# A two-layer graph convolution with mixture-of-experts: root products in one block, a table of one row per node, residual rows kept on chip

**Profiler page.** How to read it: one execution, slowest core, us unless ns; L and a number is a source line. 1 busy time by engine, 2 the same in 40 slices (tenths; PEclk the granted TensorE clock), 3 DMA queues, 4 the chain that set the end, 5 groups by cost and what they waited for, 6 DMA issues and landing times.

```text
span 1074.9 us, 12539 instructions
## 1 busy us (share of the span) xinstructions
PE 770.3 (72%) x2358; PEld 358.0 (33%) x2358; DVE 716.1 (67%) x1429; ACT 270.3 (25%) x436; POOL 636.2 (59%) x627
## 2 busy tenths in 40 slices
PE   0248258888887867762049999889788886975987
PEld 0144114333333423321024444334333333432443
DVE  4759957777778777752475765665757474745977
ACT  0274242332132312001012222131221212222331
POOL 5650366556564666554777777777777777770013
PEclk9979579999999988977569999998898989897989
DMA  5840666667766677567678787787878878774397
GB/s 135 296 118 1 231 181 191 197 207 214 226 196 182 201 232 198 158 221 247 180 202 254 243 276 253 245 258 230 295 223 263 244 237 260 229 245 166 124 374 294
DMA packets 116090, 234.48 MB, mean 218 GB/s; under 512 B 53647, under 2 KB 58131, under 8 KB 112557
## 3 DMA queue, kind: packets, MB, share of 16 engines
q0 software_dynamic: 46304, 149.99, 45.9%
q1 hardware_dynamic: 54346, 38.56, 12.1%
q10 hardware_dynamic: 15394, 45.40, 11.4%
HBM read 199.01 MB, written 40.31 MB: 223 GB/s over the span
## 4 chain that ended last, share of the span: by engine, by line
PE 24%; DMA 21%; DVE 20%; issue 15%; POOL 11%; ACT 3%; POOLq 2%; DVEq 1%; SPq 0%; ACTq 0%; PEld 0%
DMA mem<-tab,ic 17%; POOL mem L885 10%; PE pp L1244 6%; PE prow L1160 3%; PE pp L1578 3%; PE pp L1195 3%; DVE weights L952 3%; DVE acc L941 2%; PE pp L1213 2%; PE pl L1175 2%; PE prow L1145 2%; DVE mem L1444 2%; DVE mem L609 1%; PE prow L1131 1%; POOLq L882 1%
## 5 line engine op out<-in xcount | busy, mean ns | idle before, releaser
L885 POOL DMA_INDIRECT mem<-tab,ic x524 | 555.8, 1061 | 262.6 <-issue 162.6
L1005 DVE TENSOR_TENSOR acc<-acc,mem 128x512 f32<-128x512 f32 x338 | 225.3, 693 | 166.3 <-SPq L845 153.8
L1195 PE MATMUL pp<-weights,xnT 128*128 128x512 f32 x320 | 157.3, 637 | 0.0
L941 DVE TENSOR_TENSOR acc<-acc,pp 128x1024 f32<-128x1024 f32 x90 | 109.7, 1219 | 68.5 <-PE pp L1244 66.7
L1213 PE MATMUL pp<-weights,mem 128*128 128x512 f32 x320 | 142.4, 592 | 0.0
L1244 PE MATMUL pp<-weights,LT 128*128 128x512 bf16 x300 | 79.2, 411 | 48.7 <-DVE acc L943 17.4
L952 DVE TENSOR_TENSOR weights<-weights,mem 128x1024 f32<-128x1024 f32 x83 | 101.5, 1223 | 10.4 <-DVE weights L952 5.9
L1244 PE MATMUL pp<-weights,slots 128*128 128x512 bf16 x300 | 74.7, 392 | 31.6 <-DVE acc L941 21.8
L1195 PEld LDWEIGHTS pp<-weights,xnT 128*128 128x128 f32 x320 | 61.3, 202 | 73.3 <-issue 73.3
L1160 PE MATMUL prow<-weights,aggT 128*128 128x512 f32 x152 | 78.4, 653 | 10.0 <-ACT aggT L1353 9.3
L1213 PEld LDWEIGHTS pp<-weights,mem 128*128 128x128 f32 x320 | 59.9, 190 | 70.8 <-issue 70.8
(11 more groups left out here) (343 smaller groups left out, 898.3 us busy)
## 6 DMA issues: line engine op xcount, KB each, us to landing
yd<-mem ACTq DMA_DIRECT2D x18, 1024.0 KB, 5.4
weights<-yd SPq DMA_DIRECT2D x9, 2048.0 KB, 14.1
mem<-tab,ic POOLq DMA_INDIRECT x524, 3.8
weights<-in_L_ffn_W SPq DMA_DIRECT2D x9, 512.0 KB
weights<-in_L_ffn_W ACTq DMA_DIRECT2D x7, 512.0 KB
LT<-ttd ACTq DMA_DIRECT2D x5, 640.0 KB, 5.9
slots<-ttd ACTq DMA_DIRECT2D x5, 640.0 KB, 5.9
ic<-idxf SPq DMA_DIRECT2D x175, 1.0 KB
```

Of the source, the lines that this page charges most:

```text
L885: g.indirect_dma_start(rings[l][:, j, :], None, table, bass.IndirectOffsetOnAxis(ic[:, j:j + 1], 0)).then_inc(s_gather[j], 16)
L941: v.tensor_tensor(acc[:, :, :], acc[:, :, :], pp[j % 2][:, :, :], ALU.max).then_inc(S["pa"], 1)
L1005: v.tensor_tensor(acc[:, side, :], acc[:, side, :], rings[l][:, bass.ds(r % SLOTS, 1), :].rearrange("p a d -> p (a d)"), ALU.max).then_inc ...
L1195: ins = t.matmul(ph[w % 2].rearrange("p (e f) -> p e f", e=2), xnT[:, c, :], w1s[:, 2 * w:2 * w + 2, c, :], start=False, stop=c == C - 1)
```

**Timings so far.**

| what | value |
|---|---|
| median of 3 runs (lowest to highest) | 1083.13 us (1076.77 to 1156.18) |
| the profiled execution, its time / its span | 1076.93 us / 1074.9 us |
| mean granted TensorE clock of the span | 0.893 of full speed |
| busy: TensorE matmul / VectorE / ScalarE / GpSimd | 770.3 / 716.1 / 270.3 / 636.2 us |
| L1145, own root product, 80 matmuls over ten tiles | 38.6 us busy |
| L1175, layer 2's root product, 80 matmuls over ten tiles | 44.4 us busy |
| L941, maximum with a picked pair, x90 | 109.7 us busy, idle before it 68.5 us, most of it for TensorE's L1244 |
| L885, indirect gathers, x524 | 555.8 us busy, idle before them 262.6 us |

**Reference program.**

```python
def _graph_conv_max(x, src, dst, W_rel, b, W_root):
    agg = jax.ops.segment_max(x[src], dst, num_segments=N)
    agg = jnp.where(jnp.isfinite(agg), agg, 0.0)
    return agg @ W_rel.T + b + x @ W_root.T
...
h = relu(_graph_conv_max(layernorm(x), src, dst, W1_rel, b1, W1_root))
x = x + relu(_graph_conv_max(h, src, dst, W2_rel, b2, W2_root))
t = layernorm(x)
probs = softmax(t @ Wr, axis=nodes)
vals, idx = top_k(probs.T, 512)
h = gelu(einsum('ecd,edf->ecf', t[idx], W1) + b1)
x = x + scatter_add(idx, vals * (einsum('ecf,efd->ecd', h, W2) + b2))
```

**Patch.** Layer 1: own(q), the root transposes and all four parts of the root product, stands between the seventh and the eighth picked pair; layer 2's root product of the tile before is no longer split by a picked pair and stands right ahead of it. Between the layers: tab2 has one row per node (h alone), so that x is no longer copied into it; the scatter of a tile waits for one ScalarE copy, which now comes first; layer 2's gathers wait only for the first two stores of xsd, the rows that the ring overwrites. Layer 2: the residual rows of nine tiles stay on chip (x2new), one tile is stored and read back; the loads of the next tile's x and root rows use one buffer; the bias of the experts' first product lies in other buffers and is loaded later.

```diff
 
         tab1 = dram("tab1", (N + 1, 2, D))
-        tab2 = dram("tab2", (TROWS, 2, D))
+        tab2 = dram("tab2", (TROWS, D))
         srcp = dram("srcp", (1, E + RUN), I32)
...
         rootd = dram("rootd", (NQ, P, D))
         xsd = dram("xsd", (NQ, P, D))
-        x2d = dram("x2d", (NQ, P, D))
+        x2d = dram("x2d", (P, D))
         yd = dram("yd", (NQ, P, NX, D))
...
-        xload, rload = ahead[:, 0, :, :], ahead[:, 1, :, :]
+        ahead = big[:, 14 * D:16 * D].rearrange("p (a d) -> p a d", a=2)
+        xload, rload = ahead[:, 0, :], ahead[:, 1, :]
 
         yt = big[:, D:3 * D].rearrange("p (u d) -> p u d", u=2)
-        x2home = [big[:, (19 - q) * D:(20 - q) * D] for q in range(NQ - 2)] + [big[:, 3 * D:4 * D], x2t[:, :]]
+        x2home = [big[:, i * D:i * D + D] for i in (12, 13, 16, 17, 18, 19)] + [slots1[:, i * D:i * D + D] for i in range(2)]
+        x2home += [big[:, 3 * D:4 * D], x2t[:, :]]
+        x2new = x2home[0:NQ - 2] + [x2t[:, :], x2t[:, :]]
         dg = mem[:, 0:2 * NPE * P].rearrange("p (u e m) -> p u e m", u=2, e=NPE)
         wT = mem[0:9 * NX, 2 * NPE * P:2 * NPE * P + NS // 2].bitcast(BF16)
...
-            for i in range(2):
-                a.dma_start(tab[ZERO:ZERO + 1, i, :], zrow[:, :]).then_inc(S["tab"], 16)
+        for row in (tab1[ZERO:ZERO + 1, 0, :], tab1[ZERO:ZERO + 1, 1, :], tab2[ZERO:ZERO + 1, :]):
+            a.dma_start(row, zrow[:, :]).then_inc(S["tab"], 16)
         a.dma_start(srcp[0:1, E:E + RUN], zrow[:, 0:RUN].bitcast(I32)).then_inc(S["src"], 16)
         a.dma_start(rootd[0, 0:1, :], zrow[:, 0:D]).then_inc(S["hs"], 16)
...
 
-        cv.link(v.tensor_scalar(nodef[:, :], node[:, :], 2.0, 1.0, ALU.mult, ALU.add))
-        cv.link(v.tensor_scalar(k0s[:, :], pcol[:, :], 2.0, float(2 * (ZERO + 1) + 1), ALU.mult, ALU.add))
+        cv.link(v.tensor_copy(nodef[:, :], node[:, :]))
+        cv.link(v.tensor_scalar(k0s[:, :], pcol[:, :], float(ZERO + 1), None, ALU.add))
         cv.link(v.tensor_tensor(k0s[:, :], k0s[:, :], nodef[:, 0:1], ALU.subtract))
...
                     s.dma_start(w1s[:, e, :, :], fw1[e, :, :].rearrange("(c p) f -> p c f", p=P)).then_inc(S["fw"], 16)
                 s.wait_ge(S["fin"], NQ)
                 s.dma_start(w2s[:, NX - 1, :, :], fw2[NX - 1, :, :].rearrange("(c p) f -> p c f", p=P))\
+                    .then_inc(S["fw"], 16)
+                s.wait_ge(S["rp"], NQ)
+                s.dma_start(bias3[:, :, :].rearrange("p a d -> p (a d)"),
+                            b1d[:, 0:NX * FC // 2, :].rearrange("w r m -> w (r m)")).then_inc(S["fw"], 16)
+                s.dma_start(b2x[0:3, :].bitcast(BF16), b1d[:, NX * FC // 2:, :].rearrange("w r m -> w (r m)"))\
                     .then_inc(S["fw"], 16)
             else:
                 after(s, ca, n_idx1)
...
-            table = (tab1, tab2)[l].rearrange("n a d -> (n a) d")
+            table = (tab1.rearrange("n a d -> (n a) d"), tab2)[l]
             if l == 0:
                 after(g, ca, n_idx1)
             else:
-                g.wait_ge(S["xsd"], 16 * NQ)
-                g.wait_ge(S["tab2"], 16 * NQ)
+                g.wait_ge(S["xsd01"], 32)
                 g.wait_ge(S["x2s"], 16)
             if l == 0:
...
-                    g.wait_ge(S["h"], 2 * q + 2)
-                    g.indirect_dma_start(tab2.rearrange("n a d -> (n a) d"),
+                    g.wait_ge(S["h"], 2 * q + 1)
+                    g.indirect_dma_start(tab2,
                                          bass.IndirectOffsetOnAxis(nodeo[:, q:q + 1], 0),
                                          big_xs2[:, q, D:2 * D], None).then_inc(S["sc"], 16)
                 g.wait_ge(S["sc"], 16 * NQ)
...
 
-                u = q % 2
-                if isinstance(q, int):
-                    rl, xl = rload[:, u, :], xload[:, u, :]
-                else:
-                    rl, xl = (m[:, bass.ds(u, 1), :].rearrange("p u d -> p (u d)") for m in (rload, xload))
                 v.wait_ge(S["gn"], NQ + q + 1)
                 v.wait_ge(S["xl"], (q + 1) * 32)
-                v.wait_ge(S["x2s"], q * 16 + 16)
-                v.tensor_tensor(hst[:, :], pg, rl, ALU.add).then_inc(S["h2"], 1)
+                if q == NQ - 1:
+                    v.wait_ge(S["x2s"], 32)
+                v.tensor_tensor(hst[:, :], pg, rload, ALU.add).then_inc(S["h2"], 1)
                 v.wait_ge(S["h2"], q + 1)
-                v.scalar_tensor_tensor(x2t[:, :], hst[:, :], 0.0, xl, ALU.max, ALU.add).then_inc(S["x2"], 1)
+                v.scalar_tensor_tensor(x2new[q], hst[:, :], 0.0, xload, ALU.max, ALU.add).then_inc(S["x2"], 1)
                 v.wait_ge(S["x2"], q + 1)
-                v.bn_stats(st2[:, :], x2t[:, :]).then_inc(S["bn"], 1)
+                v.bn_stats(st2[:, :], x2new[q]).then_inc(S["bn"], 1)
                 v.wait_ge(S["bn"], 2 * q + 1)
                 v.sem_inc(S["apart_v"], 1)
                 v.bn_aggr(mv2[:, :], st2[:, :]).then_inc(S["bn"], 1)
...
 
-                def own(q, u):
-                    pairs(q, u, (8,))
+                def own(q):
                     root(q)
-                    root_product(q, (0, 1))
-                    pairs(q, u, (9,))
-                    root_product(q, (2, 3))
+                    root_product(q, range(C))
 
                 def pe_tile(q, u):
                     pairs(q, u, (0, 1))
...
                     next_root(q - 1)
                     pairs(q, u, (6,))
-                    next_root_product(q - 1, (0, 1))
-                    pairs(q, u, (7,))
-                    next_root_product(q - 1, (2, 3))
-                    own(q, u)
-
-                pairs(0, 0, range(8))
-                own(0, 0)
+                    next_root_product(q - 1, range(C))
+                    own(q)
+                    pairs(q, u, (7, 8, 9))
+
+                pairs(0, 0, range(7))
+                own(0)
+                pairs(0, 0, (7, 8, 9))
                 for q in range(1, NQ):
                     pe_tile(q, q % 2)
...
                 a.dma_start(xsd[bass.ds(q, 1), :, :].rearrange("a p d -> (a p) d"),
-                            big_xs[:, bass.ds(q, 1), 0, :].rearrange("p a d -> p (a d)")).then_inc(S["xsd"], 16)
-                a.dma_start(tab2[bass.ds(q * (N // NQ), N // NQ), 0, :], x[bass.ds(q * (N // NQ), N // NQ), :])\
-                    .then_inc(S["tab2"], 16)
+                            big_xs[:, bass.ds(q, 1), 0, :].rearrange("p a d -> p (a d)"))\
+                    .then_inc(S["xsd" if q > 1 else "xsd01"], 16)
 
             def next_selectors(q, u):
 
...
                 a.wait_ge(S["gn"], q + 1)
-                a.activation(hst[:, :], pg, ACT.Relu).then_inc(S["h"], 1)
-
                 a.activation(big_xs[:, bass.ds(q, 1), 1, :].rearrange("p a d -> p (a d)"), pg, ACT.Relu)\
                     .then_inc(S["h"], 1)
+                a.activation(hst[:, :], pg, ACT.Relu).then_inc(S["h"], 1)
                 a.wait_ge(S["hT"], q + 1)
                 a.activation(xnT[:, :, :].rearrange("p c m -> p (c m)"), pt1, ACT.Copy).then_inc(S["hTe"], 1)
                 background(q)
...
                 for m, d in ((xload, xsd), (rload, rootd)):
-                    if isinstance(q, int):
-                        a.dma_start(m[:, q % 2, :], d[q, :, :]).then_inc(S["xl"], 16)
-                    else:
-                        a.dma_start(m[:, bass.ds(q % 2, 1), :].rearrange("p u d -> p (u d)"),
-                                    d[bass.ds(q, 1), :, :].rearrange("a p d -> (a p) d")).then_inc(S["xl"], 16)
+                    a.dma_start(m, d[q, :, :]).then_inc(S["xl"], 16)
 
             def evacuate_agg(q):
                 a.wait_ge(S["aT"], NQ + q + 1)
...
                     a.wait_ge(S["x2"], q + 1)
-                    a.dma_start(x2d[bass.ds(q, 1), :, :].rearrange("a p d -> (a p) d"), x2t[:, :])\
-                        .then_inc(S["x2s"], 16)
+                    if q == NQ - 2:
+                        a.dma_start(x2d, x2t[:, :]).then_inc(S["x2s"], 16)
                     load_ahead(q + 1)
                 gelus(3)
                 flipped(2)
...
-                a.dma_start(tab2[N + 1:TROWS, :, :].rearrange("n a d -> (n a) d"), x[0:2 * P, :])\
+                a.dma_start(tab2[N + 1:TROWS, :], x[0:P, :])\
                     .then_inc(S["x2s"], 16)
                 after(a, ct, n_wraw)
...
         load(0)
-        s.wait_ge(S["xn"], NQ)
-        s.wait_ge(S["x2s"], 16 * NQ)
-        for q in range(NQ - 1):
-            s.dma_start(x2home[q], x2d[q, :, :]).then_inc(S["x2l"], 16)
+        s.wait_ge(S["x2s"], 32)
+        s.dma_start(x2home[NQ - 2], x2d).then_inc(S["x2l"], 16)
         s.wait_ge(S["hx"], NQ * NW)
         for i in range(3):
             s.dma_start(b2s[i * 3 * NX:(i + 1) * 3 * NX, :], b2d.rearrange("w e d -> (w e) d")).then_inc(S["b2l"], 16)
...
             v.wait_ge(S["y"], p + 1)
-            if p == 0:
-                v.wait_ge(S["x2l"], 16 * (NQ - 1))
+            if q == NQ - 2:
+                v.wait_ge(S["x2l"], 16)
```

(41 more changed lines are left out.)

**Estimate beforehand.** Layer 1 was taken as bound by VectorE's fixed order of pairs fed by TensorE and by gathers, layer 2 by its gathers; gains of 4, 5 and 2 us made about 11, so 1069 us, range 1052 to 1084.

**After the run.** The kernel now needs 0.87% more time.

The changed kernel takes 1086.32 us (median of 33 runs, 1075.62 to 1096.02), the kernel before, timed as often, 1076.0 us. The ratio is 1.0087, 95% interval 1.0067 to 1.0106: a little slower, beyond noise.

What follows compares the result with a forecast made beforehand.

Steps and rivals of the forecast that it cites:

- Short tiles lose about 3 us each, long tiles gain 4 to 6, together a gain of 4 us: Layer 1: short tiles lose about 3 us each, seventh gains 1.5, last three 4 to 6; ten tiles gain 4 us.
- The chain inside the block: Layer 1: root product about 4 us, hand-over 3.0, own product about 4; tenth pair consumed 18.9 us after seventh began.
- Between the layers 5 us: Between the layers: without the copy of x the last scatter lands near 491 us; some 5 us on the path.
- Layer 2 and the tail 2 us: Layer 2 and tail: eight stores of 256 KB and, at the tail, eight loads go; counted as 2 us.
- The way to the other side: Layer 1: root block delays VectorE 3 to 4 us per short tile, gathers hold long ones; 15 us lost, 1088 us.

**Why the prediction was wrong.**

The forecast was 1069 us, a gain of 11 us, with a range of 1052 to 1084 us; the kernel got 10 us slower. The main cause is the new order of TensorE's work in layer 1, where all root products of a tile of 128 nodes stand in one block ahead of its last three picked pairs (matmuls that pick two neighbours' rows for VectorE's maximum; ten pairs a tile). With the new order alone the kernel before took 1095.12 us against 1072.78 (ratio 1.0184), and the changed kernel with the old order put back took 1062.74 us (ratio 0.9883): the order costs some 22 us, the rest of the change gives some 10 to 13. The traces locate 14 to 15 us of the 22: 11 to 12 in layer 1's tiles and 3 behind the last tile. The rest was not found; with the new order alone some 6 us more lie behind layer 2's last aggregate (106.9 us to the end, 100.5 before).

- *Short tiles lose about 3 us each, long tiles gain 4 to 6, together a gain of 4 us.* This step failed. Tiles two to four lost 5.7, 6.1 and 4.4 us, the next three 1.3 to 1.5 each, and the last three gained only 2.2, 2.6 and 3.8: 11.7 us lost in sum, of which 11.2 are left at the last aggregate, since layer 1 began 0.6 us earlier. The chain inside the block was the right one, and its hand-over was rightly sized (own rows out of ScalarE, transposes, copy back: 3.0 us forecast, 3.03 in the trace). What the sum left out is TensorE's clock: it took each product at about 4 us, near the 3.70 of an engine at full speed. TensorE now stands idle at a tile's end, where the old order still had own-product matmuls and now only picked pairs are left, which wait for VectorE (0.72, 0.64 and 2.31 us around the start of the third tile). The first 5 us of a tile then ran at 0.73 to 0.87 of full speed in eight of tiles two to ten, where the kernel before had 1.00 in all nine, and in these eight the own product began 1.6 to 1.7 us later after the tile's start than in the one tile with 1.00. TensorE also stands idle during the hand-over, and in three tiles the own product behind it took 5.40 us and not 3.70 (granted clock 0.70 in the third). As an estimate, 1.7 us in each of eight tiles and for each of three products make some 19 us, which covers the 15 us between the gain of 4 and the loss of 11. In the other six of these tiles the same idle times of 1.72 and 0.69 us left the product at 3.70 us; what decides between the two was not found.
- *Where the block stands or what is in it.* With both products left in the block and only the hand-over taken out of it, by copying and transposing the own rows ahead of it, the kernel took 1062.71 us, some 20 us less than the changed one by the ratios to the kernel before. VectorE's longest wait in the third tile fell from 8.47 to 4.21 us, the own product was back to 3.70 us, and layer 1's last aggregate was ready 9.8 us earlier than with the old order. So the larger part of the loss is the serial exchange between TensorE and ScalarE with no picked pair to fill it, and the clock that fell over it; in the old order the ninth pair's matmuls (1.46 us) stood in that gap. The place itself is not free: with the hand-over out, the first 5 us of the third tile still ran at 0.69 of full speed.
- *Between the layers 5 us.* The mechanism was right, its size was not. With the old order the first gather came 3.0 us earlier, because the last scatter takes 7.54 us to land, not the 5 or so that the forecast had from its issue. It shares the DMA engines with nine loads of expert weights: with these issued after it, it landed in 3.82 us. The Trainium skill, page "DMA: Bandwidth & Descriptors", section "Queues, rings and completion order", says that each DMA engine takes turns between its queues packet by packet; that fits the doubled landing, though no view here shows in which order one engine took packets. In the changed kernel even the 3.0 us were spent, because the last tile's aggregate product ran at a granted clock of 0.57 (6.43 us, 3.70 before) after TensorE had idled 4.39 us. The Trainium skill, page "TensorE: Matmul & The Clock Gate", section "What's actually happening", says that the clock follows how busy the array was recently, between 1.2 and 2.4 GHz; the trace agrees. That belongs to the order, too, and not to the hand-over: with the hand-over out the product still took 6.17 us after the same 4.39 us.
- *Layer 2 and the tail 2 us.* Perhaps more, but not shown: the table part alone gave 0.36%, the table and the residual rows together 1.17%, which leaves some 8 us for the residual rows, with overlapping intervals.
- *The way to the other side.* It was named, with a loss of 15 us in layer 1 and 1088 us, and the time came near it by luck, for another reason: the long tiles were not held by gathers, since tiles with short and long lists take the same 34.5 us. TensorE held them.

**What to carry to other kernels.**

Work of one engine that needs another engine's answer in between must have independent work to fill the gap; putting it into one block to save interleaving exposes every hand-over, in each tile. When durations of matmuls are summed for a new order, ask first whether TensorE will still be busy just before them: eight matmuls of one shape cost 3.70 or up to 6.43 us here. Ask it for the end of a loop's turn as well, where only work that waits for another engine may be left. And a wait that is removed only brings the path to the next one that ends nearly as late, so look up when that one lands, under the traffic it will have.

**What the runs showed of the hardware.**

An indirect scatter of 256 KB landed in 3.82 us with one 256 KB store beside it (DMA share 0.37) and in 7.54 us beside nine 512 KB loads (1.09), so its landing is not a constant of the operation. The stretch of layer 2's gathers, from the first gather to the last aggregate, took 470.5 us in the changed kernel, 467.4 us with the old order put back and 480.3 us with the hand-over taken out of the block, with the same code for layer 2 and one profiled execution each. Against the old order put back, the run without the hand-over had gained 9.8 us at the end of layer 1; 3.3 went again between the layers and 12.9 in this stretch, and nothing was left in the whole time (1062.71 and 1062.74 us). What sets this difference in layer 2 was not found.
